# An issue order of their own for the last four graphs of a four-layer graph network

### Which function is being tuned?

```python
def attention(h, adj, W, a, axis):            # layers 0, 1 (axis 2) and 3 (axis 1)
    Wh = h @ W
    e = leaky_relu((Wh @ a1)[:, :, None] + (Wh @ a2)[:, None, :], 0.2)
    att = softmax(where(adj > 0, e, -9e15), axis)
    return einsum('bij,bjo->bio', att, Wh)     # relu after layer 0, elu after layer 3

def conv(x, w_rel, w_root, b):                 # layer 2: elu(conv(elu(conv(h))))
    return x @ w_root + b + (adj_is_1.T @ x / degree) @ w_rel

for layer in range(4):
    h = maximum(layernorm(x), 0)
    x = x + graph_operation[layer](h, adj)
```

### Which lines change?

The plan of each engine becomes a list of five. Plan 0 is the old plan with 26.36 us added to every offset (and to the offsets of the weight preparation), and graphs 0 to 27 use it. Graphs 28, 29, 30 and 31 use plans 1 to 4. The starts stay as they are. All steps, their instructions and their waits stay too; only the order in which an engine comes to the steps differs. The offsets of the new plans up to a key of about 1918 (start plus offset) are spread like times, those behind it count up in small amounts, as ranks. The diff, cut to its core (the plans of ScalarE, VectorE and GpSimd have the same form):

```diff
+PLAN_OF = [0, 0, 0, 0, 0, 0, 0, 0, 0, 0, 0, 0, 0, 0, 0, 0, 0, 0, 0, 0, 0, 0, 0, 0, 0, 0, 0, 0, 1, 2, 3, 4]
-PE_PLAN = """
-    36.922:tn:0:0 38.889:tn:0:1 44.804:vl:0:0 50.039:vl:0:1 51.774:vl:0:2 53.416:vl:0:3 55.943:ot:0:0
...
-    214.067:vl:3:2 215.732:vl:3:3 217.754:ot:3:0 228.927:pd:3:0 230.384:pd:3:1 237.587:pd:3:2 240.132:pd:3:3
+PE_PLAN_0 = """
+    63.285:tn:0:0 65.252:tn:0:1 71.167:vl:0:0 76.401:vl:0:1 78.136:vl:0:2 79.778:vl:0:3 82.306:ot:0:0
...
+    240.429:vl:3:2 242.095:vl:3:3 244.117:ot:3:0 255.290:pd:3:0 256.746:pd:3:1 263.950:pd:3:2 266.495:pd:3:3
+PE_PLAN_1 = """
...
+    127.231:pd:0:3 129.853:tn:1:0 133.324:vl:1:0 136.364:tn:1:1 143.068:vl:1:1 145.931:vl:1:2 152.346:vl:1:3
+    155.111:ot:1:0 166.751:tr:1:0 168.318:tr:1:1 170.371:pd:1:0 171.346:tr:1:2 174.957:pd:1:1 180.088:pd:1:2
+    184.805:tr:1:3 189.461:pd:1:3 192.254:tn:2:0 205.471:pp:0:0 205.521:wc:0:0 205.671:pp:0:1 205.921:tn:2:1
...
+    213.071:vl:3:2 213.121:vl:3:3 213.221:ot:3:0 213.821:pd:3:0 213.921:pd:3:1 214.021:pd:3:2 214.121:pd:3:3
+PE_PLAN_2 = """
...
+    152.297:vl:3:2 152.397:vl:3:3 152.497:ot:3:0 152.897:pd:3:0 152.997:pd:3:1 153.047:pd:3:2 153.147:pd:3:3
+PE_PLAN_3 = """
...
+    72.497:pd:0:3 76.827:tn:1:0 83.023:vl:1:0 83.073:tn:1:1 83.273:vl:1:1 83.373:vl:1:2 83.473:vl:1:3
...
+    87.773:vl:3:2 87.873:vl:3:3 88.023:ot:3:0 88.623:pd:3:0 88.723:pd:3:1 88.823:pd:3:2 88.923:pd:3:3
+PE_PLAN_4 = """
+    22.849:tn:0:0 23.049:vl:0:0 23.099:tn:0:1 23.249:vl:0:1 23.449:vl:0:2 23.549:vl:0:3 23.799:ot:0:0
...
+    30.249:vl:3:2 30.349:vl:3:3 30.449:ot:3:0 30.749:pd:3:0 30.849:pd:3:1 30.899:pd:3:2 30.949:pd:3:3
+PE_PLAN = [PE_PLAN_0, PE_PLAN_1, PE_PLAN_2, PE_PLAN_3, PE_PLAN_4]

 def steps_of(plan, prepare=()):
     turns = []
-    for word in plan.split():
-        at, name, i, t = word.split(":")
-        turns += [(start + float(at), b, name, int(i), int(t)) for b, start in enumerate(STARTS)]
+    for k, words in enumerate(plan):
+        for word in words.split():
+            at, name, i, t = word.split(":")
+            turns += [(start + float(at), b, name, int(i), int(t)) for b, start in enumerate(STARTS) if PLAN_OF[b] == k]
```

More of the change, by code:

```diff
@@ L41 @@
-"""
[L42 to L53, removed]
@@ L71 @@
-"""
[L72 to L75, removed]
-"""
+PLAN_OF = [0, 0, 0, 0, 0, 0, 0, 0, 0, 0, 0, 0, 0, 0, 0, 0, 0, 0, 0, 0, 0, 0, 0, 0, 0, 0, 0, 0, 1, 2, 3, 4]
+PE_PREPARE = [(65.18, 'w1t', 0)]
+ACT_PREPARE = [(57.78, 'hi0', 0), (73.48, 'hi1', 0), (83.72, 'hi3', 0), (88.22, 'ch', 0), (88.24, 'ch', 1), (88.26, 'ch', 2), (88.28, 'ch', 3)]
@@ new lines @@
+DVE_PREPARE = [(62.35, 'g0', 0), (73.71, 'g1', 0), (86.35, 'g3', 0)]
+POOL_PREPARE = [(88.21, 'lo3', 0), (101.91, 'cl', 0), (101.93, 'cl', 1), (101.95, 'cl', 2), (101.97, 'cl', 3)]
+PE_PLAN_0 = """
+    63.285:tn:0:0 65.252:tn:0:1 71.167:vl:0:0 76.401:vl:0:1 78.136:vl:0:2 79.778:vl:0:3 82.306:ot:0:0
+    91.914:tr:0:0 95.614:pd:0:0 104.021:tr:0:1 107.659:pd:0:1 109.152:tr:0:2 112.670:pd:0:2 120.688:tr:0:3
+    124.728:pd:0:3 129.874:tn:1:0 141.698:tn:1:1 142.069:vl:1:0 144.933:vl:1:1 146.477:vl:1:2 149.938:vl:1:3
+    151.921:ot:1:0 159.202:tr:1:0 161.437:pd:1:0 164.474:tr:1:1 165.900:tr:1:2 167.352:pd:1:1 169.268:tr:1:3
+    169.493:pd:1:2 170.438:pd:1:3 171.753:pp:0:0 178.390:pp:0:1 180.190:tn:2:0 181.732:tn:2:1 185.425:wc:0:0
+    185.920:wc:0:1 190.890:wc:0:2 191.163:wc:0:3 194.879:ag:0:0 195.799:ag:0:1 199.276:ag:0:2 201.455:ag:0:3
+    203.164:tn:3:0 205.982:tn:3:1 206.197:wc:1:0 208.919:wc:1:1 211.796:wc:1:2 215.245:wc:1:3 218.366:ag:1:0
+    222.446:ag:1:1 224.036:ag:1:2 225.837:ag:1:3 231.058:tn:4:0 232.764:tn:4:1 233.801:vl:3:0 238.461:vl:3:1
+    240.429:vl:3:2 242.095:vl:3:3 244.117:ot:3:0 255.290:pd:3:0 256.746:pd:3:1 263.950:pd:3:2 266.495:pd:3:3
@@ new lines @@
+"""
+ACT_PLAN_0 = """
+    68.657:hi:0:0 69.684:hi:0:1 73.752:cp:0:0 79.175:cp:0:1 81.321:cp:0:2 81.322:cp:0:3 83.752:pr:0:0
+    86.840:pr:0:1 88.224:ex:0:0 89.785:pr:0:2 92.311:pr:0:3 94.048:tp:0:0 101.902:ex:0:1 103.087:ro:0:0
+    106.287:tp:0:1 106.841:ex:0:2 109.509:ro:0:1 112.670:tp:0:2 117.185:ex:0:3 117.433:ro:0:2 121.180:tp:0:3
+    129.874:ro:0:3 132.619:hi:1:0 143.785:hi:1:1 146.235:cp:1:0 149.029:cp:1:1 150.021:cp:1:2 151.537:cp:1:3
+    154.932:pr:1:0 155.787:pr:1:1 157.315:ex:1:0 158.022:pr:1:2 158.023:pr:1:3 159.202:tp:1:0 162.279:ex:1:1
+    163.958:ex:1:2 164.474:tp:1:1 169.060:ex:1:3 169.267:tp:1:2 169.493:tp:1:3 178.390:pt:0:0 179.495:pt:0:1
+    180.190:hi:2:0 182.120:hi:2:1 185.425:yh:0:0 191.163:yh:0:1 193.679:yh:0:2 193.911:yh:0:3 201.821:ce:0:0
+    205.222:ce:0:1 205.737:hi:3:0 207.103:hi:3:1 210.254:yh:1:0 212.548:yh:1:1 215.729:yh:1:2 216.712:yh:1:3
+    223.849:ce:1:0 227.588:ce:1:1 232.767:hi:4:0 238.461:hi:4:1 239.720:cp:3:0 240.387:cp:3:1 241.143:cp:3:2
+    242.095:cp:3:3 245.121:pr:3:0 245.515:pr:3:1 247.948:pr:3:2 249.157:ex:3:0 250.650:pr:3:3 250.758:ex:3:1
+    253.649:ex:3:2 253.863:ex:3:3 255.290:ox:3:0 257.681:ox:3:1 267.623:ox:3:2 267.624:ox:3:3
@@ new lines @@
+"""
+DVE_PLAN_0 = """
+    29.365:mk:0:0 34.594:mk:1:0 42.989:st:0:0 51.403:av:0:0 51.680:st:0:1 52.535:mk:2:0 52.885:av:0:1
+    57.884:nm:0:0 62.432:nm:0:1 71.167:lo:0:0 73.537:lo:0:1 86.367:qq:0:0 90.179:qq:0:1 91.843:qq:0:2
+    92.311:qq:0:3 96.387:iv:0:0 106.533:iv:0:1 109.757:iv:0:2 119.800:st:1:0 121.625:av:1:0 123.448:iv:0:3
+    127.101:nm:1:0 135.778:st:1:1 135.779:av:1:1 136.499:lo:1:0 140.431:nm:1:1 143.825:lo:1:1 154.932:qq:1:0
+    156.766:qq:1:1 159.846:qq:1:2 161.422:iv:1:0 162.462:qq:1:3 162.653:iv:1:1 164.824:xo:1:0 168.123:xo:1:1
+    168.425:iv:1:2 168.570:st:2:0 169.683:xo:1:2 171.868:av:2:0 172.336:iv:1:3 177.216:xo:1:3 177.497:st:2:1
+    177.827:av:2:1 178.154:nm:2:0 179.512:nm:2:1 180.435:lo:2:0 182.190:lo:2:1 186.020:yl:0:0 191.163:yl:0:1
+    194.879:yl:0:2 194.880:yl:0:3 197.163:dg:0:0 197.193:uu:0:0 198.187:dg:0:1 198.776:uu:0:1 199.280:dg:0:2
+    199.404:uu:0:2 202.576:cm:0:0 203.076:dg:0:3 203.164:cx:0:0 203.944:uu:0:3 205.390:cm:0:1 205.391:cx:0:1
+    205.737:lo:3:0 208.111:lo:3:1 211.796:yl:1:0 213.126:yl:1:1 215.729:yl:1:2 216.712:yl:1:3 218.926:uu:1:0
+    222.984:uu:1:1 225.763:cm:1:0 225.764:cx:1:0 227.464:uu:1:2 227.507:uu:1:3 227.550:st:3:0 227.935:av:3:0
+    228.032:cm:1:1 228.033:cx:1:1 229.493:nm:3:0 230.514:st:3:1 230.641:av:3:1 231.603:nm:3:1 233.801:lo:4:0
+    238.461:lo:4:1 245.535:qq:3:0 246.469:qq:3:1 247.948:qq:3:2 250.178:iv:3:0 250.651:qq:3:3 250.901:iv:3:1
+    251.763:sc:3:0 252.647:sc:3:1 253.649:iv:3:2 254.791:sc:3:2 255.164:iv:3:3 255.165:sc:3:3 257.163:oc:3:0
+    257.693:om:3:0 260.472:oc:3:1 265.382:om:3:1 268.066:oc:3:2 268.067:om:3:2 268.068:oc:3:3 269.275:om:3:3
@@ new lines @@
+"""
+POOL_PLAN_0 = """
+    51.403:rs:0:0 56.708:rs:0:1 111.661:ad:0:0 119.203:ad:0:1 120.980:ad:0:2 125.355:rs:1:0 133.100:ad:0:3
+    135.778:rs:1:1 173.524:rs:2:0 177.957:rs:2:1 225.763:ad:2:0 226.061:ad:2:1 227.935:rs:3:0 228.642:ad:2:2
+    228.643:ad:2:3 230.641:rs:3:1 265.382:ad:3:0 267.613:ad:3:1 270.316:ad:3:2 272.671:ad:3:3
+"""
+PE_PLAN_1 = """
+    44.279:tn:0:0 45.745:vl:0:0 47.033:tn:0:1 48.034:vl:0:1 66.057:vl:0:2 75.190:vl:0:3 78.018:ot:0:0
+    83.304:tr:0:0 85.726:tr:0:1 86.148:pd:0:0 93.937:pd:0:1 94.978:tr:0:2 108.169:tr:0:3 108.244:pd:0:2
+    127.231:pd:0:3 129.853:tn:1:0 133.324:vl:1:0 136.364:tn:1:1 143.068:vl:1:1 145.931:vl:1:2 152.346:vl:1:3
+    155.111:ot:1:0 166.751:tr:1:0 168.318:tr:1:1 170.371:pd:1:0 171.346:tr:1:2 174.957:pd:1:1 180.088:pd:1:2
+    184.805:tr:1:3 189.461:pd:1:3 192.254:tn:2:0 205.471:pp:0:0 205.521:wc:0:0 205.671:pp:0:1 205.921:tn:2:1
+    206.121:wc:0:1 206.221:wc:0:2 207.471:wc:0:3 208.421:ag:0:0 208.771:ag:0:1 209.471:ag:0:2 209.571:ag:0:3
+    210.071:tn:3:0 210.521:tn:3:1 210.721:wc:1:0 210.921:wc:1:1 211.371:wc:1:2 211.521:wc:1:3 211.721:ag:1:0
+    211.821:ag:1:1 212.021:ag:1:2 212.271:ag:1:3 212.621:tn:4:0 212.771:vl:3:0 212.871:tn:4:1 213.021:vl:3:1
+    213.071:vl:3:2 213.121:vl:3:3 213.221:ot:3:0 213.821:pd:3:0 213.921:pd:3:1 214.021:pd:3:2 214.121:pd:3:3
@@ new lines @@
+"""
+ACT_PLAN_1 = """
+    43.096:hi:0:0 46.995:cp:0:0 47.070:hi:0:1 53.218:cp:0:1 70.234:cp:0:2 76.817:cp:0:3 80.101:pr:0:0
+    80.728:pr:0:1 81.356:pr:0:2 81.983:pr:0:3 84.102:ex:0:0 84.103:ex:0:1 84.429:tp:0:0 86.458:ex:0:2
+    88.377:ex:0:3 89.298:ro:0:0 89.749:tp:0:1 96.849:ro:0:1 97.439:tp:0:2 108.229:tp:0:3 108.274:ro:0:2
+    131.408:ro:0:3 132.679:hi:1:0 134.138:cp:1:0 138.876:hi:1:1 145.276:cp:1:1 149.654:cp:1:2 155.047:cp:1:3
+    156.430:pr:1:0 157.322:pr:1:1 158.214:pr:1:2 159.999:pr:1:3 161.783:ex:1:0 163.298:ex:1:1 167.709:tp:1:0
+    168.356:ex:1:2 172.225:ex:1:3 173.491:tp:1:1 179.079:tp:1:2 185.558:tp:1:3 193.709:hi:2:0 206.700:pt:0:0
+    206.800:yh:0:0 206.950:pt:0:1 207.250:hi:2:1 207.800:yh:0:1 207.850:yh:0:2 209.100:yh:0:3 210.350:ce:0:0
+    211.650:ce:0:1 211.700:hi:3:0 212.400:yh:1:0 212.450:hi:3:1 212.650:yh:1:1 213.150:yh:1:2 213.300:yh:1:3
```

(66 more changed lines are left out.)

85 lines of the change are left out of this document (added).

### What did one profiled run look like?

How to read it: one execution, slowest core, us unless ns; L and a number is a source line. 1 busy time by engine, 2 the same in 40 slices (tenths; PEclk the granted TensorE clock), 3 DMA queues, 4 the chain that set the end, 5 groups by cost and what they waited for, 6 DMA issues and landing times.

```text
span 1974.8 us, 35788 instructions
## 1 busy us (share of the span) xinstructions
PE 1913.9 (97%) x12164; PEld 1712.5 (87%) x12164; DVE 1680.3 (85%) x4928; ACT 1265.1 (64%) x2824; POOL 589.0 (30%) x915
## 2 busy tenths in 40 slices
...
DMA packets 53491, 72.29 MB, mean 37 GB/s; under 512 B 1728, under 2 KB 36544, under 8 KB 53312
## 3 DMA queue, kind: packets, MB, share of 16 engines
...
## 4 chain that ended last, share of the span: by engine, by line
PE 93%; DVE 3%; DMA 1%; ACT 1%; issue 1%; POOL 0%; SPq 0%; POOLq 0%; DVEq 0%; ACTq 0%
PE ps L573 22%; PE ps L493 11%; PE ps L583 11%; PE ps L495 10%; PE ps L494 10%; PE ps L529 7%; PE ps L621 6%; PE ps L624 6%; PE ps L561 5%; PE ps L553 2%; PE ps L595 1%; DMA prob<-adj 1%; DVE prob L441 0%; DVE prob L419 0%; DVE pen L392 0%
## 5 line engine op out<-in xcount | busy, mean ns | idle before, releaser
L573 PE MATMUL ps<-h,tprob 128*128 128x256 f32 x2048 | 486.0, 382 | 8.0 <-ACT tprob L329 6.9
L573 PEld LDWEIGHTS ps<-h,tprob 128*128 128x128 f32 x2048 | 373.2, 190 | 61.2 <-ACT prob L316 3.9
L320 ACT ACTIVATE prob<-prob,neg_max 128x512 f32<-128x512 f32 x384 | 274.3, 716 | 7.0 <-DVE neg_max L441 7.0
L441 DVE CUSTOM_DVE_ANT_0 prob<-prob,pen 128x512 f32<-128x512 f32 x384 | 266.1, 700 | 8.8 <-ACT prob L316 8.5
L309 ACT ACTIVATE ht_hi<-ps 128x512 fp32r<-128x512 f32 x320 | 191.6, 599 | 118.3 <-PE ps L529 116.5
L419 DVE TENSOR_SCALAR prob<-xs,mean_var,rstd 128x256 f32<-128x256 f32 x512 | 235.1, 505 | 37.2 <-POOL rstd L278 37.1
L316 ACT ACTIVATE prob<-ps,h 128x512 f32<-128x512 f32 x384 | 256.2, 687 | 3.7 <-PE ps L553 1.9
L583 PE MATMUL ps<-h,prob 128*128 128x256 f32 x1024 | 244.6, 382 | 6.0 <-DVE h L480 6.0
L278 POOL TENSOR_TENSOR rstd<-var_eps,half_t 128x2 f32<-128x2 f32 x256 | 241.8, 945 | 20.0
L493 PE MATMUL ps<-wg_hi,ht_hi 128*128 128x258 f32 x768 | 235.7, 307 | 2.1 <-DVE ht_lo L429 1.1
L313 ACT ACTIVATE h<-ps 128x258 f32<-128x258 f32 x384 | 147.7, 385 | 136.0 <-PE ps L495 132.0
...
## 6 DMA issues: line engine op xcount, KB each, us to landing
...
```

Source lines behind the costliest of these rows:

```text
L320: act.activation(prob[s][:, t, :], prob[s][:, t, :], ACT.Exp, scale=-1.0, bias=neg_max[s][:, t:t + 1], accum_out=row_sum[s][:, t:t + 1])\
L441: dve.tensor_tensor_reduce(prob[s][:, t, :], prob[s][:, t, :], penalties[s][:, t, :], -1.0, -LOWEST, ALU.add, ALU.min, neg_max[s][:, t:t + ...
L573: mm = pe.matmul(ps[s][:, 0, 0:D], tprob[s][:, j * P:(j + 1) * P], h[s][:, j, 0:D], start=(j == 0), stop=(j == T - 1))
```

### How fast was the old version?

| what | us |
|---|---|
| median of the timed runs | 1977.26 |
| time of the profiled execution | 1976.58 |
| span of the profiled execution | 1974.8 |
| TensorE matmul busy | 1913.9 (97%) |
| VectorE busy | 1680.3 (85%) |
| ScalarE busy | 1265.1 (64%) |
| GpSimd busy | 589.0 (30%) |
| chain that ended last | PE 93%, DVE 3%, DMA 1%, ACT 1% |

### Did it help?

Change in run time: -0.9%.

The changed kernel takes 1959.63 us, the median of six runs (1956.58 to 1962.96), against 1977.03 us of the kernel before in as many runs: a ratio of 0.991 with a 95% interval of 0.9896 to 0.9924, or 17.4 us. The time lies inside the forecast range of 1956 to 1973 us, 3.4 us under the forecast value.

The account below looks back on a forecast made before the run. TensorE was taken to set the pace in the steady stretch, with gains only in the last 115 us: 26.2 - 7.2 + 5.9 = 24.9 us at most, 14 us expected, giving 1963 us, range 1956 to 1973 us.

Parts of the forecast that it names:

- The removable idle: Last 115 us: 26.2 us without a matmul, less 7.2 us, plus 5.9 us of clock: 24.9 us at most, 14 expected.
- the loss of an order fixed from modelled durations: Last layers of four graphs: engines in fixed order stand at late inputs, one reason to expect 14 of 24.9 us.
- From the last product on the critical chain to the end: End of the kernel: some 7 us of elu, addition and store behind the last product can't go; 7.2 us subtracted.
- the four stores that were feared to come in a bunch: Four graphs' last layers together: normalizations, softmaxes and stores come in a bunch, one reason to expect 14 of 24.9 us.
- The clock: Last matmuls, clock 0.62 and 0.73: 18.3 us would be about 12.4 us at full clock, so 5.9 us to be had.
- that the start and the middle cost what they did: Start and middle of the kernel: graphs 0 to 27 keep their order, so no change in cost there.
- The way to the other side: Graph 31's chain among three others: twenty late waits of 1.5 us cost 30 us, about 1983 us; chance of slower 0.08.

Follow-up runs that it names:

- the two crossings: New order to the end of graph 27, then old: 1995.2 us; old order to there, then new: 1972.43 us; kernel before, beside them: 1975.89 us.

### Why was the prediction right, and where a step of it was not?

**The cause of the gain.** In the kernel before, graph 31 passes its last layer alone. TensorE then waits for normalization, softmax and scaling, with nothing of another graph to do: 14.8 us of waits in that layer, 6.4 and 6.0 us the longest, out of 26.0 us of idle from 1860 us to the end. The new order has the last layers of graphs 28, 29 and 31 between each other, and the idle is 10.5 us. This is shown by taking it away alone: with graph 31's last layer put behind the other graphs' steps on all engines, and all else as in the changed kernel, the time was 1977.5 us against 1959.6 us, and waits of 6.0 and 4.2 us for VectorE were back. The idle from 1860 us on was then 23.1 us, and no gain was left (the kernel before took 1975.3 us beside it), as the idle ahead of 1860 us stayed. The 2.9 us from 23.1 to 26.0 are probably the overlap of earlier layers, which no run took away by itself.

**The removable idle: the place right, the size too small.** The forecast took the gain out of the last 115 us, 24.9 us of idle and slow clock at most, and expected 14. The tail gave 15.5 us of idle (26.0 less 10.5), busy time from 1500 us on fell by 7.6 us, and the stretch ahead of the tail took 4.6 us of idle back. What was over-estimated is the loss of an order fixed from modelled durations: in the tail only 5.0 us of waits are left. They are the 10.5 us less the 5.5 us from the last matmul (its end at 1950.85 us) to the end of the span (1956.3 us). From the last product on the critical chain to the end it was 7.2 us in both kernels, as forecast; the four stores that were feared to come in a bunch cost nothing. These 7.2 us were counted as idle that can't go, but matmuls off the chain run for 1.7 us of them.

**The clock: about right in size, and the exact match is luck.** The forecast gave 5.9 us for matmuls no longer at a clock of 0.62 and 0.73. Matmul busy time of the whole execution fell from 1913.9 to 1908.0, by 5.9 us as well, but that is a sum of two things. In the first 60 us the order is the same, yet the profiled execution of the changed kernel had a mean clock of 0.89 there and the one before 0.94, so that 164 matmuls took 33.1 us where 169 had taken 31.1. That is no effect of the change: with graph 31's last layer put back it was 0.94 again, and with the old order up to graph 27 it was 0.89. From 1500 us on, 2803 matmuls took 440.6 us where 2796 had taken 448.2, which is 7.6 us less. An estimate from windows of 5 us of the kernel before (1940 to 1970 us: busy time times what was missing of the full clock) puts 6.1 us of this down to the clock; the rest is open.

What the clock is worth in time was tested by itself: the kernel before, with 28 useless products in three of its last waits (6.4, 1.7 and 6.0 us), took 1971.8 us against 1975.3 us, and the last 24 matmuls of its chain took 5.4 us instead of 8.5. So the falling clock cost the kernel before some 3.5 us (2.4 to 5.9), and perhaps more, as it still fell once in that run. (With 54 products in the same waits it stayed at 1.00 from 1930 to 1970 us, but they took some 23 us, more than the waits they filled, and the kernel took 1979.9 us against 1975.9 us.)

In the kernel before the granted clock was 1.00 up to 1940 us, and fell after TensorE had begun a wait of 6.4 us; it was 0.50 again from 1960 to 1965 us, behind a wait of 6.0 us. The two levels of 1.2 and 2.4 GHz are 0.50 and 1.00 in the records. In the kernel before the last 24 matmuls of the chain, most at 0.50, came every 0.35 us (8.47 / 24); with the 28 products, at 1.00, every 0.23 us (5.43 / 24).
The Trainium skill, in "TensorE: Matmul & The Clock Gate", section "Part 1: The HAM clock gate (the 'warmup' mystery)", says that activity releases the throttle, and that the ratio which this activity monitor sets is either 4/8 or 8/8. The trace agrees: the lower level came behind waits of 6.4 and 6.0 us, useless work in these waits kept the upper one for longer, and means such as 0.76 are of windows that hold both levels.

**The step that failed: that the start and the middle cost what they did.** Graphs 0 to 27 do keep their order, but from about 1600 us on the steps of graphs 28 to 30 stand elsewhere between them. TensorE idles 5.2 us between 1500 and 1860 us, where it idled 0.6. These 4.6 us were put at nothing, and that the forecast came out within 3.4 us is in part luck: this miss and the larger gain in the tail go against each other. The 4.6 us couldn't be had back by a mere cut. With the old order up to the end of graph 27 and the new one behind it, the early idle was 0.1 us and the tail as short as in the changed kernel, but 11.4 us of idle stood at the seam, the clock fell there to 0.66 for a stretch of 10 us, and the kernel took 1972.4 us. The list suggests why: the steps of graph 30 that have to catch up need others' work beside them, and with the old order ahead that work had been done. Whether another order has the short tail without the 4.6 us was not tried.

The sum from 1500 us on closes: 15.5 us less idle in the tail, 4.6 us more idle before it and 7.6 us less busy time make 18.5 us, by which the two profiled spans differ (1974.8 and 1956.3 us). The timed medians differ by 17.4 us. The slower start put the changed kernel 1.1 us behind at 1500 us, so that the new order gave some 19.6 us in this pair of executions.

**The way to the other side, half right.** The forecast named an order in which one late step holds up all, at some 1983 us. The new order doesn't do that: its waits in the tail are 1.2 us at the longest. A plainer merge does it, and worse: with the old order up to the end of graph 27, and then the four graphs interleaved by the share of their work done, so that they also end together, the kernel took 2032.8 us, with 49.9 us of idle from 1860 us on. With the same head and the new order behind it, it took 1972.4 us. Ending together is thus not enough for the gain. What fits all runs is that each engine's list needs ready work of another graph at the places where one graph would wait; the new order, laid out from modelled durations, has it at most of them, and neither the merge by share nor the two crossings had it everywhere.

**What limits the end now.** Of the 5.0 us of waits left in the tail, 4.2 lie where VectorE is busy nearly all the time. In the changed kernel's window of 1905 to 1925 us:

```profile
1905.00:1925.00 20.00, 15.83 (x125) 14.64 (x123) 19.83 (x60) 11.88 (x27) 10.81 (x18) 1.00 0.00 1
```

VectorE is busy for 19.83 of 20 us and TensorE for 15.83; in the window from 1920 to 1940 us ScalarE is as full (19.37 us), but TensorE idles for only 1.8 us there. That VectorE's load sets the end is read from these rows and from waits for it, and was not tested. Which of VectorE's steps would have to go to another engine was not tried.
